# The values' bias added at the transposed means, and the bank read first taken for each turn

**Profiler page.** How to read it: one execution, slowest core, us unless ns; L and a number is a source line. 1 busy time by engine, 2 the same in 40 slices (tenths; PEclk the granted TensorE clock), 3 DMA queues, 4 the chain that set the end, 5 groups by cost and what they waited for, 6 DMA issues and landing times.

```text
span 1080.5 us, 31629 instructions
## 1 busy us (share of the span) xinstructions
PE 1003.4 (93%) x11553; PEld 810.0 (75%) x11553; DVE 931.0 (86%) x2442; ACT 899.8 (83%) x1811; POOL 818.5 (76%) x1042
## 2 busy tenths in 40 slices
PE   2769998999999998999999999899999999999997
PEld 1447876778888886777878788678788888877775
DVE  5868889899888889988888998988998888888872
ACT  2266897888999898789899988789998999899885
POOL 1036876788888888678888888777888888888896
PEclk9688999999999999999999999999999999999998
DMA  4210222121222221122221211221111222211110
GB/s 117 44 40 7 49 48 43 27 43 24 44 43 63 44 44 22 24 43 44 43 44 27 58 32 36 43 43 32 33 38 31 43 44 43 44 41 33 35 25 6
DMA packets 22138, 42.81 MB, mean 40 GB/s; under 512 B 4688, under 2 KB 17760, under 8 KB 17888
## 3 DMA queue, kind: packets, MB, share of 16 engines
q1 hardware_dynamic: 21984, 40.80, 17.5%
HBM read 4.87 MB, written 2.10 MB: 6 GB/s over the span
## 4 chain that ended last, share of the span: by engine, by line
PE 62%; DVE 26%; issue 6%; ACT 4%; DMA 1%; POOL 0%; SPq 0%; DVEq 0%; POOLq 0%; ACTq 0%
PE bank L749 14%; PE bank L768 11%; PE bank L718 10%; PE bank L719 9%; DVE bank L520 6%; PE bank L803 5%; DVE mx L524 5%; DVE QB L591 4%; PE bank L696 3%; PE bank L797 3%; PE bank L698 3%; PE bank L697 3%; DVE g_den L677 2%; DVE xn L567 2%; DVE mx L529 1%
## 5 line engine op out<-in xcount | busy, mean ns | idle before, releaser
L380 POOL TENSOR_TENSOR p_lo<-probs,p_hi 128x512 f16<-128x512 f32 (+1 forms) x640 | 687.7, 1081 | 91.6 <-ACT p_hi L422 82.1
L411 ACT ACTIVATE probs<-bank 128x512 f32<-128x512 f32 (+1 forms) x640 | 353.5, 552 | 62.4 <-PE bank L719 54.3
L422 ACT ACTIVATE p_hi<-probs 128x512 f16<-128x512 f32 (+1 forms) x640 | 373.4, 583 | 21.9 <-POOL probs L394 21.3
L749 PEld LDWEIGHTS bank<-V,p_hi 128*128 128x128 f16 x5120 | 251.3, 99 | 138.3 <-issue 91.2
L749 PE MATMUL bank<-V,p_hi 128*128 128x65 f16 (+1 forms) x5120 | 328.5, 196 | 9.9 <-POOL p_lo L380 9.6
L749 PE MATMUL bank<-V,p_lo 128*128 128x65 f16 x2560 | 300.6, 195 | 0.0
L718 PE MATMUL bank<-QA,KA 128*128 128x512 f32 (+3 forms) x768 | 285.6, 381 | 1.4 <-ACT probs L411 1.3
L768 PE MATMUL bank<-KA,QA 128*128 128x512 f32 (+3 forms) x768 | 259.2, 374 | 12.7 <-DVE KA L591 6.5
L719 PE MATMUL bank<-QB,KB 65*128 65x512 f32 (+3 forms) x768 | 268.9, 350 | 0.0
L520 DVE CUSTOM_DVE_ANT_0 bank<-bank,causal 128x128 f32<-128x128 f32 (+3 forms) x512 | 246.3, 495 | 14.0 <-PE bank L768 12.3
L394 POOL TENSOR_SCALAR_AFFINE_SELECT probs<-probs 128x128 f32<-128x128 f32 (+1 forms) x384 | 143.4, 373 | 143.4 <-ACT probs L411 142.8
(11 more groups left out here) (103 smaller groups left out, 1133.2 us busy)
## 6 DMA issues: line engine op xcount, KB each, us to landing
QA<-QA SPq DMA_DIRECT2D x32, 512.0 KB, 4.2
KB<-KA SPq DMA_DIRECT2D x32, 512.0 KB, 4.3
x_sb<-in_L_attn_x_dram SPq DMA_DIRECT2D x4, 512.0 KB, 4.7
out_dram<-out_sb SPq DMA_DIRECT2D x32, 64.0 KB, 1.5
QB<-neg_max SPq DMA_DIRECT2D x64, 4.0 KB
w_nat<-in_L_attn_Wq_dram SPq DMA_DIRECT2D x8, 64.0 KB, 1.9
w_nat<-in_L_attn_Wk_dram SPq DMA_DIRECT2D x8, 64.0 KB, 2.4
bv_all<-in_L_attn_bv_dram SPq DMA_DIRECT2D x1, 512.0 KB, 5.9
```

The source lines that it names most:

```text
L380: inc(pool.tensor_tensor(out=p_lo[:, n % PART_SLOTS, P:P + cols], in0=probs[:, n % SLOTS, 0:cols], in1=p_hi[:, n % PART_SLOTS, P:P + cols] ...
L411: inc(nc.scalar.activation(probs[:, n % SLOTS, 0:cols], score_ps[n % 2][:, 0:cols], ACT.Exp, scale=1.0 / SCALE), probs_ready)
L422: inc(nc.scalar.activation(p_hi[:, n % PART_SLOTS, P:P + cols], probs[:, n % SLOTS, 0:cols], ACT.Copy), p_hi_ready)
L749: last = mm(dst if v.shape[-1] == D + 1 else dst[:, 0:D], p, v, start=first, stop=x == len(products) - 1 and (j == i or j == i + 1), skip_ ...
```

**Timings so far.**

- Median of 3 runs: 1079.21 us (1078.4 to 1081.84)
- The profiled execution: its time, its span: 1082.17 us, 1080.5 us
- TensorE busy (PE): 1003.4 us, 93%
- VectorE busy (DVE): 931.0 us, 86%
- ScalarE busy (ACT): 899.8 us, 83%
- GpSimd busy (POOL): 818.5 us, 76%
- TensorE weight load (PEld): 810.0 us, 75%
- Mean granted TensorE clock: 0.972

**Reference program.**

```python
xn = _layernorm(x)                                     # x: 4 x 1024 x 128
q = einsum('bse,hde->bhsd', xn, Wq) + bq               # 16 heads of 64; k and v likewise
scores = einsum('bhsd,bhtd->bhst', q, k) / scale       # scale = sqrt(64)
scores = where(causal, -inf, scores)
att = softmax(scores, axis=-1) / scale
z = einsum('bhst,bhtd->bhsd', att, v)
z = z.reshape(b, s, h * dh)                            # heads before tokens: a reshape, no transpose
s = z @ proj
g = silu(xn @ quantize_int4(kernel) + bias + (xn @ lora_a) @ lora_b)
out = x + s * g
```

**Change tried.** The bias of the values is no longer added to each value; since the weights of a softmax sum to one, it is added once to the means: ScalarE adds it, as the bias operand, while it copies the transposed means out of PSUM. For that the zT bank is laid out by head, and the copy's two instructions go by head instead of by token block. The values' turn has no v_sb: ScalarE scales the bank into V1, and VectorE scales the same bank and subtracts V1 from it, so that the bank is free after V2. The bias is loaded as 64 values in a column for each head, twice, instead of as a row broadcast to 128 partitions. The common list of steps is replaced by one list for each engine, with a time for each step, and each turn takes the bank that by these times is read first. In the lists the values' turns stand at 7.75 and 10.75 instead of 7 and 11, V1 at 8.75 and 11.75 instead of 8 and 12, V2 at 8.78 and 11.78 instead of 10 and 13, and the last two row maxima of the first unit stand after its first scores.

```diff
-V_TIMES = [("v", (7, 11)), ("v_add", (7, 11)), ("v1", (8, 12)), ("v2", (10, 13))]
...
-PRE += [(kind, 0, n) for n in range(2) for kind in ("v", "v_add", "v1", "v2")]
-PRE += [("max", 0, n) for n in range(NMX, 2 * NMX)] + [("w", 1, 0)]
...
-TURN_OF = {x: n for n, x in enumerate(TURNS)}
-LAST_TURN = {x: TURNS[n - RING] if n >= RING else None for n, x in enumerate(TURNS)}
+AT = {
+    "pe": {
+        "score": (0, 1, 2, 3, 4, 5, 6, 7, 8, 9, 10, 11, 12, 13, 14, 15, 16, 17, 18, 19),
+        "pv": (4.3, 5.3, 6.3, 7.3, 8.3, 9.3, 10.3, 11.3, 12.3, 13.3, 14.3, 15.3, 16.3, 17.3, 18.3, 19.3, 20.3, 21.3,
+            22.3, 23.3),
+        "max": (-11.9, -10.9, -10.13, -10.11, -8.9, -8.13, -8.11, -7.9, -7.13, -5.9, -5.13, -5.11, -4.9, -4.13, -3.9,
+            -2.9, -2.13, -1.9, -0.9, -0.13, -0.11, -0.09, 1.1, 2.1),
+        "maxT": (-3.5, 4.5),
...
+V_AT = {
+    "pe": {
+        "v": (7.75, 10.75),
+    },
+    "act": {
+        "v1": (8.75, 11.75),
+    },
+    "dve": {
+        "v2": (8.78, 11.78),
+    },
+}
...
+def program(engine):
+
+    steps = []
+    for kind, times in AT[engine].items():
+        steps += [(u * UNIT + t, kind, u, n) for u in range(UNITS) for n, t in enumerate(times)]
+    for kind, times in V_AT.get(engine, {}).items():
+        steps += [((q - 1) * QUAD * UNIT + (n // V_A_UNIT) * UNIT + times[n % V_A_UNIT], kind, q, n)
+                  for q in range(1, QUADS) for n in range(T)]
+    steps += ONCE.get(engine, [])
+    steps.sort(key=lambda step: step[0])
...
+TURN_BANKS = 4
+READ_BY = {"qk": ("dve", "qk_lo"), "v": ("dve", "v2"), "max": ("dve", "max"), "maxT": ("dve", "neg_max"), "zT": ("act", "zT_copy"),
...
+def deal_banks():
+
+    bank_of, before = {}, {}
+    holder, free_at = [None] * TURN_BANKS, [-1000.0 + n for n in range(TURN_BANKS)]
+    for _, kind, u, n in PROGRAM["pe"]:
+        if kind in READ_BY:
+            at = min(range(TURN_BANKS), key=lambda x: free_at[x])
+            bank_of[kind, u, n], before[kind, u, n] = at, holder[at]
+            engine, step = READ_BY[kind]
+            holder[at], free_at[at] = (kind, u, n), READ_AT[engine, step, u, n]
+    return bank_of, before
...
-            name = {"qk": lo_ready, "v": v_stored, "maxT": neg_max_ready, "zT": zT_copied, "proj": gated,
+            name = {"qk": lo_ready, "v": v2_ready, "maxT": neg_max_ready, "zT": zT_copied, "proj": gated,
...
-            sp.dma_start(bv_all[:, :], bv_row.partition_broadcast(P)).then_inc(s["consts_loaded"], 16)
+            for c in range(2):
+                sp.dma_start(bv_col[c * D:(c + 1) * D, :], bv_cols, allow_slow_non_contiguous=True).then_inc(s["consts_loaded"], 16)
...
@@ ScalarE @@
-                    wait(act, v_stored, u, n + 1)
-                    inc(nc.scalar.activation(V1[:, par, n, :, 0:D], by_head(v_sb[:, n % 2, :]), ACT.Copy), v1_ready)
+                    wait(act, turn_ready["v"], u, n + 1)
+                    if u == 0 and n == 0:
+                        act.wait_ge(s["v_scaled"], 1)
+                    inc(nc.scalar.activation(V1[:, par, n, :, 0:D], by_head(turn_bank(("v", u, n))[:, :]), ACT.Copy,
+                                             scale=v_scale[:, 0:1]), v1_ready)
...
-                    for tp in range(2):
-                        row = (2 * n + tp) * 16
-                        src = turn_bank(("zT", u, n))[:, tp * 2 * P:(tp + 1) * 2 * P].rearrange("p (h a c) -> p c h a", h=2, c=8)
-                        ins = nc.scalar.copy(zT[:, :, :, row:row + 16], src)
+                    for h in range(2):
+                        head = u % HP * 2 + h
+                        src = turn_bank(("zT", u, n))[:, h * 2 * P:(h + 1) * 2 * P].rearrange("p (t a c) -> p c t a", t=2, c=8)
+                        dst = zT[:, :, h, n * 32:(n + 1) * 32].rearrange("p c (t a) -> p c t a", t=2)
+                        ins = nc.scalar.activation(dst, src, ACT.Identity, bias=bv_col[:, head:head + 1])
...
@@ VectorE @@
-                elif kind == "v_add":
-                    wait(dve, turn_ready["v"], u, n + 1)
-
-                    wait(dve, v1_ready, u, n + 1 - 2)
-                    cols = slice(u % 2 * HALF, (u % 2 + 1) * HALF)
-                    inc(nc.vector.scalar_tensor_tensor(out=v_sb[:, n % 2, :], in0=turn_bank(("v", u, n))[:, :],
-                                                       scalar=v_scale[:, 0:1], in1=bv_all[:, cols], op0=ALU.mult,
-                                                       op1=ALU.add), v_stored)
                 elif kind == "v2":
 
                     wait(dve, v1_ready, u, n + 1)
-                    inc(nc.vector.tensor_tensor(out=V2[:, par, n, :, :], in0=by_head(v_sb[:, n % 2, :]),
-                                                in1=V1[:, par, n, :, 0:D], op=ALU.subtract), v2_ready)
+                    inc(nc.vector.scalar_tensor_tensor(out=V2[:, par, n, :, :], in0=by_head(turn_bank(("v", u, n))[:, :]),
+                                                       scalar=v_scale[:, 0:1], in1=V1[:, par, n, :, 0:D], op0=ALU.mult,
+                                                       op1=ALU.subtract), v2_ready)
...
-                    then(nc.vector.tensor_scalar(bv_all[:, :], bv_all[:, :], v_scale[:, 0:1], None, ALU.mult))
+
+                    nc.vector.tensor_scalar(bv_col[:, :], bv_col[:, :], v_scale[:, 0:1], 1.0 / SCALE, ALU.mult, ALU.mult
+                                            ).then_inc(s["v_scaled"], 1)
...
@@ TensorE @@
-                    if LAST_TURN[turn]:
-                        name, before, at = freed(LAST_TURN[turn])
+                    if HELD_BEFORE[turn]:
+                        name, before, at = freed(HELD_BEFORE[turn])
                         wait(pe, name, before, at)
...
                         for tp in range(2):
                             for h in range(2):
-                                c = (tp * 2 + h) * P
+                                c = (h * 2 + tp) * P
```

More of the change, by code:

```diff
@@ L39 @@
 NMX = len(MAXES)
-SPLIT_LAG = 1
-LAG = 4
 SLOTS = 4
@@ L75 @@
[L75 to L104, removed]
@@ L113 @@
[L113 to L123, removed]
-}
@@ L125 @@
[L125 to L136, removed]
@@ L137 @@
-TURN_KINDS = ("qk", "v", "max", "maxT", "zT", "proj", "w", "wv", "gate", "xT", "gk", "v_bound")
-TURNS = [x for x in PRE + [y for u in range(UNITS) for y in unit_items(u)] + TAIL if x[0] in TURN_KINDS]
-TURN_OF = {x: n for n, x in enumerate(TURNS)}
-LAST_TURN = {x: TURNS[n - RING] if n >= RING else None for n, x in enumerate(TURNS)}
+UNIT = 2 * NPC
+V_A_UNIT = T // QUAD
+LAST = UNITS - 1
+AT = {
[6 more added lines that the diff above has]
+        "maxT": (-3.5, 4.5),
+        "qk": (-19.3, -17.3, -14.3, -13.3),
+        "zT": (18.6, 26.6),
+        "proj": (28.7,),
+        "gate": (12.5,),
+    },
+    "act": {
+        "score": (0, 1, 2, 3, 4, 5, 6, 7, 8, 9, 10, 11, 12, 13, 14, 15, 16, 17, 18, 19),
+        "split": (1.2, 2.2, 3.2, 4.2, 5.2, 6.2, 7.2, 8.2, 9.2, 10.2, 11.2, 12.2, 13.2, 14.2, 15.2, 16.2, 17.2, 18.2,
+            19.2, 20.2),
+        "qk": (-19.3, -17.3, -14.3, -13.3),
+        "zT_copy": (18.6, 26.6),
+        "g_exp": (13.5,),
+    },
+    "dve": {
+        "max": (-11.9, -10.9, -10.13, -10.11, -8.9, -8.13, -8.11, -7.9, -7.13, -5.9, -5.13, -5.11, -4.9, -4.13, -3.9,
+            -2.9, -2.13, -1.9, -0.9, -0.13, -0.11, -0.09, 1.1, 2.1),
+        "qk_lo": (-18.5, -16.5, -13.5, -12.5),
+        "z": (7.6, 15.6, 16.6, 24.6),
+        "neg_max": (-3.4, 4.6),
+        "g_y": (12.6,),
+        "silu": (19.7, 20.7, 21.7),
+        "out": (29.7,),
+    },
+    "pool": {
+        "score": (0, 1, 2, 3, 4, 5, 6, 7, 8, 9, 10, 11, 12, 13, 14, 15, 16, 17, 18, 19),
+        "split": (1.2, 2.2, 3.2, 4.2, 5.2, 6.2, 7.2, 8.2, 9.2, 10.2, 11.2, 12.2, 13.2, 14.2, 15.2, 16.2, 17.2, 18.2,
+            19.2, 20.2),
+    },
+    "sp": {
+        "qk": (-19, -17, -14, -13),
+        "neg_max": (-3.4, 4.6),
+        "out": (29.8,),
+    },
+}
@@ new lines @@
+V_AT = {
+    "pe": {
+        "v": (7.75, 10.75),
+    },
+    "act": {
+        "v1": (8.75, 11.75),
+    },
+    "dve": {
+        "v2": (8.78, 11.78),
+    },
+}
+ONCE = {
[13 rows of a table added]
+    "dve": [(-30, "stats", 0, 0), (-29, "w", 0, 0), (-28, "norm", 0, 0), (-27, "v_bound", 0, 0),
[8 rows of a table added]
+    "pool": [(-30, "stats", 0, 0), (62.8, "stats", 0, 1), (222.8, "stats", 0, 2), (382.8, "stats", 0, 3)],
+    "sp": [(-29, "w", 0, 0), (-1, "w", 1, 0), (11.9, "w", 2, 0), (31.9, "w", 3, 0), (51.9, "w", 4, 0),
+        (71.9, "w", 5, 0), (91.9, "w", 6, 0), (111.9, "w", 7, 0)],
+}
@@ new lines, in program @@
+def program(engine):
[7 more added lines that the diff above has]
+    steps.sort(key=lambda step: step[0])
+    for kind in {step[1] for step in steps}:
+        numbers = [step[2:] for step in steps if step[1] == kind]
+        assert numbers == sorted(numbers), (engine, kind)
+    return steps
@@ new lines @@
+PROGRAM = {engine: program(engine) for engine in ("pe", "act", "dve", "pool", "sp")}
+TURN_BANKS = 4
```

(41 more changed lines are left out.)

**Estimate beforehand.** The prediction took TensorE to bound the kernel. From 1079.2 us it subtracted 6 us in the steady part and 4.5 us at the start, giving 1068.7; it predicted 1069 us, between 1059 and 1079.

**After the run.** The edit cost 1.9% of the run time.

| | before | after |
|---|---|---|
| Median | 1078.81 us (4 runs) | 1098.1 us (4 runs, 1097.05 to 1099.28) |
| Ratio to before | | 1.0193 (1.0159 to 1.0228) |
| Profiled execution: its time, its span | 1082.17, 1080.5 us | 1097.05, 1095.3 us |
| First unit's output on VectorE, from the start | 117.8 us | 98.9 us |
| From there to the last unit's | 960.0 us | 993.8 us |

The kernel became 1.9% slower. The start became shorter: the first output comes 18.9 us earlier. The 31 units behind it took 33.8 us more. A plain unit is one without extra steps in the middle of the run; it lost 1.5 us.

The account below looks back on a forecast made before the run.

Parts of the forecast that it names:

- TensorE bounds the kernel: Between 234 and 1038 us TensorE is busy 780.0 of 804.0 us, so only some of 24 us can be won there.
- VectorE is relieved of 52.3 us: On VectorE: the bias pass goes, 64 times 744 ns, 47.6 us; V2 falls from 818 to 744 ns, 4.7 us more.
- VectorE catches up: Steady part: TensorE's stops shrink by 6 us, 5 of 15.2 before the row maxima's transposition and 1 of bank waits.
- Some of the relief is lost: On VectorE: V2 right behind V1 waits for ScalarE, as the keys' low parts do, 1.2 us each.
- ScalarE has the same number of passes of the same size: On ScalarE: the change leaves number and size of passes as they were; no gain or loss was put on it.
- The start wins 4.5 us: First 60 us: 3 us from four bias passes, 1.5 us from shorter bias passes and two maxima moved behind first scores.
- The rival told ahead: V2's waits on ScalarE total 75 us while banks are held; TensorE stands 11 us more, about 1090 us; slower: chance 0.09.

**Why the prediction was wrong.**

The main cause of the 19.3 us is the order of VectorE's steps, not its work. V1 and V2 are the two fp16 parts of the values: ScalarE makes V1 from a PSUM bank, VectorE makes V2 from the same bank and V1. KA are the keys, of which ScalarE makes a first part and VectorE the low part. VectorE takes its steps in the order of its list. In the new lists V2, which now frees the values' bank and so was put early, stands ahead of row maxima and gate and waits for ScalarE's V1; and the division of the means moved behind the wait for KA that it used to fill. TensorE then finds its banks unread: in four plain units (units in the middle of the run without extra steps) it is idle for 6.7 us instead of 1.8. Four measurements show it:

- In the kernel before, putting V1 and V2 early, with no other edit, took it from 1080.25 to 1152.0 us. That is more than the changed kernel lost; V2 itself also lasted longer there (918 for 818 ns), and the granted clock was 0.95 in some units.
- In the kernel before, putting the division of the means behind the last low part of the keys, with no other edit, took it from 1081.09 to 1092.57 us.
- In the changed kernel with its staging tile back (the values stored once in SBUF, so that the bank is free after one pass), putting V2 behind the maxima and the division ahead took 1124.6 us down to 1086.05 us. Of the 33.8 us that the changed kernel lost between its first and last output, 20.6 were back, although VectorE had 64 passes more to do.
- In the changed kernel as it is, with the bank held until V2, V1 and V2 right behind their turn and the division ahead gave 1091.19 us, 0.5 of the 1.5 us that a plain unit had lost.

With the banks dealt as they are, V2 cannot go behind the maxima while it frees the bank, since the fourth maximum is written into that bank; whether another dealing leaves room for it was not tried. So how much of the loss the hold forces, through the place of V2, stays open. (The Trainium skill, "PSUM — Partial Sum Buffer", section "Engine vs sequencer instructions", says that the queues of ScalarE, VectorE and GpSimd are strictly first in, first out; the trace agrees, with VectorE standing 1.63 us for KA while the 0.6 us of dividing the means, which needed nothing of KA, stood behind it.)

Step by step:

- TensorE bounds the kernel, and of its time between 234 and 1038 us only the 24 us in which it stands can be won. Right for the kernel before. What was missed is the other direction: at 97% busy there was far more to lose than to win, and the idle time of the same 804 us rose to 47.4 us.
- VectorE is relieved of 52.3 us, 47.6 by the bias pass and 4.7 by a shorter V2. Right for these passes: the bias pass is gone, and V2 took 48.0 us in all instead of 52.4. VectorE's busy time fell from 931.0 to 888.4 us, 42.6 less, as the records of neighbouring operations overlap. Two operations that the change does not touch moved too: a product of the gate went from 292 to 797 ns, 16.2 us more in all, and the sum into the output from 727 to 399 ns, 10.5 us less.
- So VectorE catches up, and 6 us of TensorE's stops vanish. This step failed. It took VectorE's lateness for a lack of free time. VectorE was late where it stood in order behind ScalarE, and the change added such places. The stops at the transposed maxima rose from 15.2 to 19.8 us between 234 and 1038 us, and 19.1 us of stops released by V2 came on top.
- Some of the relief is lost, as V2 waits behind V1. The sign was right and the weight too small: VectorE's idle time before V2 rose from 6.3 to 27.4 us, and it lies in front of steps that free banks.
- ScalarE has the same number of passes of the same size. The number was right, the size not: the copy of the means went from 375 to 470 ns and V1 from 629 to 686. With the old copy back, and the bias left out, the kernel took 1094.98 us, 3.1 less than the changed kernel's 1098.1.
- The start wins 4.5 us. Too small: the first output came 18.9 us earlier. The first score starts at 43.3 us instead of 49.6, and from 50 to 100 us the granted clock is 1.00 instead of 0.82, on 44.7 us of TensorE's work for 39.3. Which part of the change wins the most of it was not tried.
- The rival told ahead, V2 waiting for V1 while the bank is held, about 1090 us, had the right mechanism in part. It priced VectorE's wait at 75 us where 27.4 us of idle time came, and what TensorE then stands at 11 us, where 23.4 us came between 234 and 1038 us alone. With the bank freed after one pass, and VectorE's order as changed, the kernel was not faster but took 1124.6 us; the hold gave the reason to put V2 early, and freeing the bank alone did not remove the cost.

The prediction read the costs of single passes and never compared the two orders of VectorE's steps, which the diff held in full: 7.5 for the last low part of the keys and 7.6 for the division of the means, two steps that had stood the other way round.

Taking the banks by time is no part of the loss: with rotation put back the changed kernel took 1124.81 us instead of 1098.1.

Open: with the staging tile back and VectorE's order mended, a plain unit takes 31.2 us, 0.7 more than in the kernel before; of them 0.4 lie at the transposed maxima. VectorE's joining of the two halves of the maxima ahead of that stop lasts up to 0.64 us in four units, for 0.47. Where it started under a split of GpSimd (31 of 64 times), it ended, but for once, 0.02 to 0.03 us behind the end of a split, so its length goes by where GpSimd is at that moment. The gate's product lasts 777 ns there too, for 292. What these two cost TensorE was not tried, nor was the earlier second values' turn on TensorE, which all kernels with the new lists share.

**What to carry to other kernels.**

Where engines take their steps in fixed lists and the busiest one has no slack, compare each engine's order before and after a change, step by step, and mark each step that waits for another engine: what stands behind it inherits the wait, and independent work belongs in front of it. An engine at 86% busy can be late through its order alone: here it got 42.6 us less to do, and TensorE stood longer for it. When mending one such place changes nothing, look whether the wait has only moved to the next one before dropping the theory: here the division of the means moved ahead left 1101.8 us, V1 and V2 right behind their turn 1103.7, and both together gave 1091.2.

**What the runs showed of the hardware.**

VectorE's operations with two inputs in SBUF last longer while GpSimd splits, that is, subtracts the rounded part of the probabilities (p_hi) from them. The sum into out_sb, 128x128, is the same in both kernels; the kernel before, then the changed one, with what GpSimd did at the time:

```profile
503.91 1.17 POOL L380 TENSOR_TENSOR p_lo<-probs,p_hi 128x512 f16<-128x512 f32 x1
...
504.45 0.77 DVE L644 TENSOR_TENSOR out_sb<-out_sb,x_sb 128x128 f32<-128x128 f32 x1
```

```profile
498.96 0.41 POOL L434 TENSOR_SCALAR_AFFINE_SELECT probs<-probs 128x256 f32<-128x256 f32 x1
499.22 0.29 DVE L685 TENSOR_TENSOR out_sb<-out_sb,x_sb 128x128 f32<-128x128 f32 x1
499.34 0.96 POOL L420 TENSOR_TENSOR p_lo<-probs,p_hi 128x384 f16<-128x384 f32 x1
```

Started under a two-input pass of GpSimd it took 0.77 us, started beside its mask 0.29. It did not just run slower: of the 32 sums of the kernel before, 26 started under a split, and each of them ended 0.15 us behind the end of a split, whether it lasted 0.72 or 1.25 us; the other six took 0.29 us. In the changed kernel six started so. The gate's product of the same shape went the other way: one of 32 started under a split before, all 32 after, and its mean rose from 292 to 797 ns. V2 from v_sb and V1, both in SBUF, took 1.29 us in the kernel before with V2 early where a split of GpSimd ran beside it, and 0.69 us where GpSimd stood; V2 with one input in PSUM had a mean of 751 ns. (The Trainium skill, "GPSIMD Engine Reference", section "1. Specifications", says that GpSimd and VectorE share SBUF interfaces and contend where VectorE has two SBUF inputs; these durations agree.) A mean such as 818 ns for V2 before is thus a mix that moves with the order of steps.
